# A sandwich layer with quantised attention: probabilities and attention result turned by DMA instead of on TensorE

**Trace summary.** How to read it: one execution, slowest core, us unless ns; L and a number is a source line. 1 busy time by engine, 2 the same in 40 slices (tenths; PEclk the granted TensorE clock), 3 DMA queues, 4 the chain that set the end, 5 groups by cost and what they waited for, 6 DMA issues and landing times.

```text
span 1671.4 us, 36140 instructions
## 1 busy us (share of the span) xinstructions
PE 1590.2 (95%) x10080; PEld 896.7 (54%) x10080; DVE 1343.2 (80%) x3108; ACT 978.0 (59%) x2390; POOL 826.4 (49%) x962
## 2 busy tenths in 40 slices
PE   5799999999999999999999999999999996999998
PEld 3455555555555555555555555555555553444543
DVE  7788888788878887888788878887888889667744
ACT  3566666566666666666666666666666673322311
POOL 4466555555555555555555555555555552101100
PEclk9899999999999999999999999999999998899999
DMA  7105100000000000000000000000000001010100
GB/s 244 51 27 110 43 27 26 27 26 27 26 27 26 26 26 27 26 26 26 27 26 26 27 27 26 26 27 27 26 26 27 1 10 30 13 45 20 38 26 26
DMA packets 25965, 57.55 MB, mean 34 GB/s; under 512 B 2784, under 2 KB 4544, under 8 KB 25792
## 3 DMA queue, kind: packets, MB, share of 16 engines
q1 hardware_dynamic: 23328, 51.07, 9.4%
q0 software_dynamic: 2464, 4.23, 1.4%
HBM read 55.32 MB, written 4.19 MB: 36 GB/s over the span
## 4 chain that ended last, share of the span: by engine, by line
PE 90%; DVE 4%; issue 3%; DMA 1%; ACT 1%; POOL 1%; SPq 0%; DVEq 0%; POOLq 0%; ACTq 0%
PE ps_p L683 9%; PE ps_p L684 8%; PE ps_p L685 8%; PE ps_t L735 8%; PE ps_p L707 7%; PE ps_p L708 6%; PE ps_o L748 4%; PE ps_o L750 4%; PE ps_o L749 4%; PE ps_s L720 4%; PE ps_s L722 4%; PE ps_s L721 4%; PE ps_s L909 3%; PE ps_s L910 3%; PE ps_p L923 2%
## 5 line engine op out<-in xcount | busy, mean ns | idle before, releaser
L409 POOL TENSOR_SCALAR prob<-prob,inv_sum 128x512 f32<-128x512 f32 (+3 forms) x512 | 295.7, 578 | 543.4 <-DVE inv_sum L1016 508.9
L1000 DVE SCALAR_TENSOR_TENSOR y<-ps_p,wo_scale,y 128x512 f32<-128x512 f32 x512 | 371.3, 745 | 83.2 <-PE ps_p L708 79.2
L536 ACT ACTIVATE pt_hi<-ps_t 128x512 f16<-128x512 f32 (+3 forms) x512 | 198.9, 434 | 236.1 <-PE ps_t L735 236.1
L527 ACT ACTIVATE prob<-prob,exp_bias 128x512 f32<-128x512 f32 (+3 forms) x512 | 280.7, 550 | 34.0 <-DVE exp_bias L1010 33.8
L683 PE MATMUL ps_p<-x_hi,w_hi 128*128 128x512 f16 x640 | 247.7, 387 | 15.0 <-issue 6.3
L684 PE MATMUL ps_p<-x_lo,w_hi 128*128 128x512 f16 x640 | 247.1, 386 | 0.0
L685 PE MATMUL ps_p<-x_hi,w_lo 128*128 128x512 f16 x640 | 246.7, 385 | 0.0
L1010 DVE CUSTOM_DVE_ANT_0 prob<-ps_s,mask 128x512 f32<-128x512 f32 (+3 forms) x512 | 228.5, 485 | 16.3 <-PE ps_s L722 13.7
L1022 DVE TENSOR_TENSOR pt_lo<-ps_t,pt_hi 128x512 f16<-128x512 f32 (+3 forms) x512 | 225.7, 483 | 0.0
L399 POOL TENSOR_TENSOR rot<-rot,swap 128x512 f32<-128x512 f32 x160 | 203.7, 1273 | 15.2 <-DVE rot L978 1.4
L396 POOL TENSOR_TENSOR swap<-swap,sin 128x512 f32<-128x512 f32 x160 | 203.5, 1272 | 10.9 <-DMA wo_scale<-o_scales 3.1
(11 more groups left out here) (111 smaller groups left out, 2934.0 us busy)
## 6 DMA issues: line engine op xcount, KB each, us to landing
w_code<-w_codes SPq DMA_DIRECT2D x36, 384.0 KB, 3.0
w_scale<-w_scales SPq DMA_DIRECT2D x36, 384.0 KB, 3.9
o_code<-o_codes SPq DMA_DIRECT2D x35, 256.0 KB, 2.7
swap<-x SPq DMA_DIRECT2D x16, 256.0 KB, 2.6
out<-z SPq DMA_DIRECT2D x16, 256.0 KB, 2.0
ffn_w<-x SPq DMA_DIRECT2D x3, 1024.0 KB, 9.4
ffn_w<-gate_t POOLq DMA_DIRECT2D x1, 1376.0 KB, 10.2
ffn_w<-up_t POOLq DMA_DIRECT2D x1, 1376.0 KB, 15.8
```

Of the source, the lines that this page charges most:

```text
L409: pool.tensor_scalar(t, t, inv_sum[:, hp, i:i + 1], P_UP, ALU.mult, ALU.mult).then_inc(norm_done, 1)
L527: act.activation(prob[:, hp, P_AT[i]:P_AT[i] + w], prob[:, hp, P_AT[i]:P_AT[i] + w], ACT.Exp, bias=exp_bias[:, hp, i:i + 1], scale=-1.0, a ...
L1000: dve.scalar_tensor_tensor(tile, ps_p[:, bank, :], scale, tile, ALU.mult, ALU.add).then_inc(o_add, 1)
```

**Timings so far.**

- time, median of 3: 1672.77 us
- profiled execution: time, span: 1673.2 us, 1671.4 us
- granted TensorE clock, mean: 0.988
- busy PE, DVE, ACT, POOL: 1590.2, 1343.2, 978.0, 826.4 us (95, 80, 59, 49%)
- DMA over the span: 57.55 MB, 34 GB/s
- heads between 600 and 1200 us: 57 executions, 10.5 us each
- chain that ended last: PE 90%, DVE 4%, issue 3%, DMA 1%, ACT 1%, POOL 1%

**Task.**

```python
x = x + layernorm(attn(layernorm(x)))
x = x + layernorm(ffn(layernorm(x)))
# attn: x is (4, 512, 512); 32 query heads, 8 key/value heads, head size 128
q = rope(h @ dequant(q_codes, q_scales)); k = rope(h @ dequant(k_codes, k_scales))
v = h @ dequant(v_codes, v_scales)              # w = (code - 8) * scale of a group of 128 rows
scores = q k^T * 128**-0.5, causal
out = softmax(scores) v                         # each k, v head serves 4 query heads
return out.reshape(b, s, 4096) @ dequant(o_codes, o_scales)
# ffn: silu(x Wg * sg) * (x Wu * su), then Wd * sd; 512 -> 1376 -> 512
```

**Patch.** The exponentials get a factor of 4096 through their bias and stay unnormalised. ScalarE writes their high half and GpSimd their low half, both 128x1280, and two transposing DMAs from the SyncE queue write `pt_hi` and `pt_lo`. `attend` now has the turned probabilities stationary and V moving, in 30 matmuls of 128 columns. Four ScalarE copies scale its row tiles by the inverse sums, ScalarE and GpSimd split the result, and two more DMAs turn it. The two halves of RoPE change places by two DMAs in place of two ScalarE copies, the product with the sine goes from GpSimd to VectorE and the low half from VectorE to GpSimd; dequantisation goes from GpSimd to VectorE. The output projection runs two heads behind, over a ring of four PSUM banks in place of two.

```diff
-        ps_t = psum("ps_t", [P, 2, 512])
-        ps_p = psum("ps_p", [P, 2, 512])
+        ps_p = psum("ps_p", [P, RING, 512])
...
+            def turn_p_hi(n, hp):
+                after(sp, oq_ps, n - 1)
+                sp.wait_ge(p_hid, n + 1)
+                sp.dma_start_transpose(pt_hi[:, hp, :, :], p_hi[:, :]).then_inc(pt_hi_in, 16)
+            def turn_p_lo(n, hp):
+                sp.wait_ge(p_lod, n + 1)
+                sp.dma_start_transpose(pt_lo[:, hp, :, :], p_lo[:, :]).then_inc(pt_lo_in, 16)
+            def turn_o(n, hp):
+                after(sp, o_ps, (n - 1) * KT)
+                sp.wait_ge(oq_hid, n + 1)
+                sp.dma_start_transpose(ot_hi[:, hp, :, :], o_hi[:, :]).then_inc(ot_hi_in, 16)
+                sp.wait_ge(oq_lod, n + 1)
+                sp.dma_start_transpose(ot_lo[:, hp, :, :], o_lo[:, :]).then_inc(ot_lo_in, 16)
...
+                for h in range(HG):                      # SyncE, one unit
+                    n = U * HG + h
+                    turn_p_hi(n, h % 2)
+                    ...swap_halves of the pieces made one head ago...
+                    turn_p_lo(n, h % 2)
+                    turn_o(n - 1, (h - 1) % 2)
...
-            def rotate(V, vpar, piece, acted, taken):
-                pool.tensor_tensor(swap[:, buf, :], swap[:, buf, :], sin[:, :], ALU.mult).then_inc(sin_done, 1)
-                pool.tensor_tensor(rot[:, buf, :], rot[:, buf, :], swap[:, buf, :], ALU.add).then_inc(rot_sum, 1)
-            def normalise(n, hp):
-                        pool.tensor_scalar(t, t, inv_sum[:, hp, i:i + 1], P_UP, ALU.mult, ALU.mult).then_inc(norm_done, 1)
+            def rope_add(V, vpar, piece, taken):
+                pool.tensor_tensor(rot[:, buf, :], rot[:, buf, :], swap[:, buf, :], ALU.add).then_inc(rot_sum, 1)
+            def rope_low(V, vpar, piece):
+                pool.tensor_tensor(lo, rot[:, buf, :], hi, ALU.subtract).then_inc(rot_lo, 1)
+            def p_low(n, hp):
+                pool.tensor_tensor(p_lo[:, :], prob[:, hp, :], p_hi[:, :], ALU.subtract).then_inc(p_lod, 1)
+            def o_low(n):
+                pool.tensor_tensor(o_lo[:, :], o_f[:, :], o_hi[:, :], ALU.subtract).then_inc(oq_lod, 1)
...
+            def p_high(n, hp):
+                act.activation(p_hi[:, :], prob[:, hp, :], ACT.Copy).then_inc(p_hid, 1)
+            def o_norm(n, hp):
+                for i in range(TT):
+                    act.activation(o_f[:, i * P:(i + 1) * P], ps_o[:, i * P:(i + 1) * P], ACT.Copy,
+                                   scale=inv_sum[:, hp, i:i + 1]).then_inc(oq_norm, 1)
+                act.activation(o_hi[:, :], o_f[:, :], ACT.Copy).then_inc(oq_hid, 1)
...
-            def transposes(n, hp, g):
-                        mm = pe.transpose(ps_t[:, bank, col + j * P:col + (j + 1) * P],
-                                          prob[:, hp, P_AT[i] + j * P:P_AT[i] + (j + 1) * P], ident[:, :])
-                    pe.matmul(o, vh, pt_hi[:, j, j * P:S], start=(j == 0), stop=False)
-                    pe.matmul(o, vh, pt_lo[:, j, j * P:S], start=False, stop=False)
-                    mm = pe.matmul(o, vl, pt_hi[:, j, j * P:S], start=False, stop=(j == TT - 1))
+            def attend(n, upar, hp, v_taken):
+                pe.wait_ge(pt_hi_in, 16 * (n + 1))
+                pe.wait_ge(pt_lo_in, 16 * (n + 1))
+                for i in ORDER:
+                    for j in range(i + 1):
+                        pe.matmul(o, ph, vh, start=(i == ORDER[0] and j == 0), stop=False)
+                        pe.matmul(o, ph, vl, start=False, stop=False)
+                        mm = pe.matmul(o, pl, vh, start=False, stop=(i == ORDER[-1]))
```

More of the change, by code:

```diff
@@ L52, with slot_sequence, place, bank_of @@
 NO_MINIMUM = 3.0e38
+EXP_UP = math.log(P_UP)
 GROUPS = ((3,), (2,), (1, 0))
+ORDER = (3, 2, 1, 0)
 NG = len(GROUPS)
+DONE = (1, 2, 4)
 S_AT = {3: (0, 0), 2: (1, 0), 1: (2, 0), 0: (2, 256)}
-T_AT = {3: (0, 0), 2: (1, 0), 1: (0, 0), 0: (0, 256)}
 P_AT = {3: 0, 2: 512, 1: 896, 0: 1152}
 PW = 1280
-DONE = (1, 2, 4)
-FULL = (("K",), ("V", "Q0"), ("Q1",), ("Q2", "Q3"))
+BLOCKS = PW // P
+RING = 4
+FULL = (("K", "V"), ("Q0", "Q1"), ("Q2",), ("Q3",))
 LAST = (("Y0",), ("Y1",), ("Y2", "X0"), ("Y3", "X1"))
 START = ("K", "V", "Q0", "Q1", "Q2", "Q3")
+ROPED = tuple(piece for piece in START if piece != "V")
+def slot_sequence(pieces):
+    return ("O0", "O1", "O2") + pieces + ("O3",)
 def sequence(slots):
[L76 to L92, removed]
+    return tuple(x for pieces in slots for x in slot_sequence(pieces))
+ENTRIES = len(sequence(FULL))
+def place(slots, h, name):
+    return sum(len(slot_sequence(p)) for p in slots[:h]) + slot_sequence(slots[h]).index(name)
+def bank_of(U_parity, e):
+    return (ENTRIES * U_parity + e) % RING
 def pieces_before(U):
@@ L100, in outs_before, with made, made_before, swaps_landed @@
 def outs_before(U):
[L102 to L112, removed]
+    return HG * KT * U - 2 * KT
+def made(U, r, h, slots):
+    return [(U + 1, 1 - r, piece, bank_of(r, place(slots, h, piece)), pieces_before(U) + START.index(piece) + 1)
+            for piece in slots[h] if piece[0] in "KVQ"]
+def made_before(U, r, h, slots):
+    return made(U, r, h - 1, slots) if h else made(U - 1, 1 - r, HG - 1, FULL)
 def rope_index(V, piece):
-    return (HG + 1) * V + (0 if piece == "K" else 1 + int(piece[1]))
+    return len(ROPED) * V + ROPED.index(piece)
+def swaps_landed(V, vpar, piece):
+    return 32 * ((rope_index(V, piece) >> 1) + 1)
 def after(eng, sem, value):
@@ L190, in layer @@
         q_lo = sb("q_lo", [P, HG, S], F16, att)
+        other = sb("other", [P, 2, S], F32, att)
         prob = sb("prob", [P, 2, PW], F32, att)
[L192 to L195, removed]
+        p_hi = sb("p_hi", [P, PW], F16, att)
+        p_lo = sb("p_lo", [P, PW], F16, att)
+        o_f = sb("o_f", [P, S], F32, att)
+        o_hi = sb("o_hi", [P, S], F16, att)
+        o_lo = sb("o_lo", [P, S], F16, att)
+        ot_hi = sb("ot_hi", [P, 2, TT, P], F16, att)
+        ot_lo = sb("ot_lo", [P, 2, TT, P], F16, att)
         cos = sb("cos", [P, S], F32, att)
@@ L198, in layer @@
         mask = sb("mask", [P, S], F32, att)
+        low = sb("low", [P, 2, TT], F32, att)
         exp_bias = sb("exp_bias", [P, 2, TT], F32, att)
@@ L249, in layer @@
         s_ps = sem("s_ps")
-        max_done = sem("max_done")
+        low_done = sem("low_done")
+        bias_done = sem("bias_done")
         exp_done = sem("exp_done")
         inv_done = sem("inv_done")
[L253 to L259, removed]
+        p_hid = sem("p_hid")
+        p_lod = sem("p_lod")
+        pt_hi_in = sem("pt_hi_in")
+        pt_lo_in = sem("pt_lo_in")
+        oq_ps = sem("oq_ps")
+        oq_norm = sem("oq_norm")
+        oq_hid = sem("oq_hid")
+        oq_lod = sem("oq_lod")
+        ot_hi_in = sem("ot_hi_in")
+        ot_lo_in = sem("ot_lo_in")
         o_ps = sem("o_ps")
@@ L301, in load_w @@
             def load_w(n, buf):
-                after(sp, w_prod, n - 1)
+                if isinstance(n, int) and n < KT + 2:
+                    after(sp, w_prod, n - 1)
+                else:
+                    sp.wait_ge(w_lod, n - 1)
                 sp.sem_inc(sp_passed)
@@ L334, in _ @@
             sp.dma_start(wo_scale[:, :, :], o_scales).then_inc(table_in, 16)
-            for m in range(2):
-                load_o(m, m)
+            load_o(0)
+            swap_halves(0, 0, "K")
             load_w(4, 0)
+            swap_halves(0, 0, "Q0")
             load_w(5, 1)
-            for m in range(2, 5):
-                load_o(m, m % 2)
+            swap_halves(0, 0, "Q1")
+            swap_halves(0, 0, "Q2")
             for t, src in ((gate_f, gate_s), (up_f, up_s)):
                 sp.dma_start(t[:, :], src).then_inc(sc_in, 16)
[L343 to L351, removed]
             def load_res(t):
@@ L355, in load_res, with unit @@
                 sp.dma_start(xres[:, t % 2, :], x[t // TT, (t % TT) * P:(t % TT + 1) * P, :]).then_inc(res_in[t % 2], 16)
-            sp.wait_ge(rot_sum, 5 * UNITS)
-            for t in range(TT):
-                load_res(t)
+            def unit(U, r, slots=FULL, first=False, more=True, last=False):
+                for h in range(HG):
+                    n = U * HG + h
+                    turn_p_hi(n, h % 2)
+                    if first and h == 0:
+                        swap_halves(0, 0, "Q3")
+                    else:
+                        for V, vpar, piece, bank, taken in made_before(U, r, h, slots):
+                            if piece != "V":
+                                swap_halves(V, vpar, piece)
+                    turn_p_lo(n, h % 2)
+                    if not (first and h == 0):
+                        turn_o(n - 1, (h - 1) % 2)
+                    if first:
+                        load_o(h + 1)
+                    elif h == 1 and not last:
+                        load_o(U + HG)
+                    if h == 1 and more:
+                        load_w(U + 6, r)
```

(152 more changed lines are left out.)

425 lines of the change are left out of this document (200 added, 225 removed).

**Outcome.** Faster: a run takes 2.4% less time than it did.

The kernel after took 1631.2 us (median of 4, 1628.2 to 1634.5) beside 1672.57 us before: ratio 0.9757, 95% interval [0.9732, 0.9782]. It is 41 us faster, 0.32 us for each of the 128 heads.

What follows compares the result with a forecast made beforehand. TensorE was taken to bound attention at 10.5 us a head; ten transposes (1.1 us) leave it, but GpSimd and the two-slot way hold a head at 9.9 us, saving 128 x 0.6 = 77 us: 1595 us, range 1540 to 1900.

Steps and rivals of the forecast that it cites:

- TensorE alone: Attention with TensorE as the only limit: a head would take 9.4 us, 128 heads save 141 us, about 1530 us.
- TensorE bounds the attention.: Attention before the change: TensorE's matmuls are 90% of the chain and a head takes 10.5 us.
- Ten transposes cost 1.1 us per head.: TensorE in attention: ten f32 transposes leave it per head; seven held it 0.77 us, so ten cost 1.1 us.
- Thirty matmuls of 128 columns cost nothing extra.: Attention products on TensorE: the same 3840 columns in 30 matmuls, one every 0.06 us, at no extra cost.
- GpSimd needs 3.2 us for the low half of the probabilities, 1.3 for the result's.: GpSimd per head: these two plus 3.2 us RoPE, together 7.7 us, or 9.6 us when rotating two pieces.
- A head takes 9.7 to 10 us, 9.9 us.: Attention time per head after the change: at 9.9 us it saves 128 x 0.6 = 77 us, giving 1595 us.
- the way of a head through two slots: Scores through exponentials, high half, low half and turning DMA to products: needs 18 to 20 us of two slots.
- 896 KB are 7.0 us of the queue, which fits.: Four turning DMAs per head in one queue, at the plain rate of 384 KB in 3.0 us.
- The rival that the prediction named: Turns over 1.5 times plain cost, or SyncE held issuing: queue sets 12 us per head, 1860 us; slower's chance 0.46.

**Why the prediction was right in direction and 36 us too low.**

**Main cause of the outcome.** The transposes' 1.1 us per head left TensorE, which bounded the kernel, and 0.71 us per head came back as TensorE waiting, mostly for the turned probabilities. With the turning DMAs of the probabilities left out the kernel took 1539.65 us instead of 1631.2 us; with all turning DMAs replaced by plain ones of the same bytes it took 1544.35 us. TensorE alone would have allowed about 1530 us, so nearly the whole loss lies in what a turning DMA costs more than a plain one. It costs more in two places, and each by itself gives back more than half of the 87 us between the kernel with turning and the one with plain DMAs: plain copies in pieces of 256 bytes, which cost the DMA engines more, gave 1594.95 us, and plain copies with SyncE held about 0.55 us longer for each gave 1592.7 us. The two overlap, and no run divides the 87 us between them.

The forecast gave faster a chance of 0.50 and slower one of 0.46, so it hardly chose a direction; that the sign came out right says little for it.

**"TensorE bounds the attention."** Right: busy 97.6% of the stretch from 200 to 1300 us before (1073.08 of 1100). With every transpose doubled the kernel grew by 92.6 us.

**"Ten transposes cost 1.1 us per head."** Right as time at the engine (fourteen in 1.52 us in the doubled kernel), too high as a rate of exchange: doubling them cost 0.72 us per head, and stalls that were already between TensorE's instructions took up at least part of the rest. Moving them off TensorE was worth nearly the 1.1 us once their replacement was cheap: with plain DMAs in place of the turning ones the kernel took 128 us less than before, 1.0 us per head.

**"Thirty matmuls of 128 columns cost nothing extra."** Right but for 0.04 us: 1.67 us per head for 1.63 us at full clock.

**"GpSimd needs 3.2 us for the low half of the probabilities, 1.3 for the result's."** Slightly high, 2.71 and 1.16 us. GpSimd was 68% busy between 200 and 1300 us, 6.9 us of a head where the prediction counted 7.7. It isn't the bound, but its fixed order matters: once the turns are cheap, the scores wait for its low half of the rotated query (32.4 us in 1100 us of the kernel with plain copies, by the waits view).

**"A head takes 9.7 to 10 us, 9.9 us."** This is the term that was off, in size: between 600 and 1200 us a head took 10.15 to 10.2 us, and the saving over all was 0.32 us per head where 0.6 us was forecast. The prediction gave the way of a head through two slots 18 to 20 us; two slots took 20.3 us. Two things were missing from the count. SyncE issues in program order, and every turn held it 1.2 to 1.35 us, every swap about 0.55 us: 2 x 1.35 + 2 x 1.21 + 2.5 x 0.55 = 6.5 us of a 10.2 us head by the usual lengths. All its issues in the trace add up to 798 of 1100 us. And in the slot with two rotated pieces, one of four, four swaps stand ahead of the turn of the low half, which in one case read from the trace was ready 3.7 us before it went out. With the swaps moved ahead of the turn of the high half, and nothing else changed, the kernel took 1605.57 us. Part of that gain may have come another way: GpSimd's wait for the swapped halves fell from 118.9 to 9.3 us in 1100.

**"896 KB are 7.0 us of the queue, which fits."** The number was met by luck. The prediction took the landing time of plain loads and left out the swaps; what agrees with it is engine time with the swaps in it. The queue's share of 16 engines grew from 9.4% of 1671.4 us to 65.7% of 1631.3 us, which is (1071.8 - 157.1) / 128 = 7.1 us per head. "It fits" was the wrong conclusion: at a share of 0.80 capacity that fits on average didn't bring a tile in time. In the case just named the turned low half landed after 5.1 us, where the median is 3.5. The rival that the prediction named (a turn dearer than a plain copy, SyncE held while it issues) was at work in both of its halves, but gave back 87 us of the gain, not more than all of it.

The Trainium skill, "Advanced Engine Details and Errata", X-Bar Transpose (TRN2), says that transposing DMAs are as fast as regular ones. The traces don't agree for this shape: 320 KB landed in 3.5 us turned and 2.4 us plain, and the queue's DMA engine time was 1072 us with turns and 667 us with plain copies of the same bytes. Of the 1.1 us to landing 0.9 are SyncE's issue, so behind the issue the two do land about equally fast (about 2.1 and 2.0 us). The Trainium skill, "VectorE: DVE Perf Modes", The three transpose paths, gives 1309 ns for one 128x128 bf16 block by DMA. Ten of them one after the other would be 13 us, an estimate from the page; the trace has 3.5 us for ten f16 blocks in one transfer.

**Not settled.** The low clock after some long waits is seen in the trace (0.54 in one case), and no run isolates its price. The first sixteen heads lost about 10 us against the kernel before, and TensorE was busy 64.3 us of the first 100 us where it was 71.8 us; what makes the start slower no run shows.

**What to carry to other kernels.**

Work that leaves the bounding engine pays only as far as its replacement arrives in time: follow one tile from where it is ready to where it is used, through the queue that issues its transfer, and count what stands ahead of it there, not only the bytes. Count a DMA's issue time on its queue like an instruction of an engine, and put transfers that have long been ready ahead of a turn that still has to wait for its data. Look at what the issuing engine waits for: one that hardly ever waits may itself be the bound. To see what a transfer costs a kernel, run it with a cheaper one of the same bytes before trying better orders.

**What the runs showed of the hardware.**

- A turning DMA held SyncE for 1.21 us at 128 KB and 1.35 us at 320 KB; a plain one of either size for about 0.5 us.
- The turns moved in small packets (483,040 packets under 512 bytes in the kernel after, 474,848 in the one with plain pieces of 256 bytes), and cost more DMA engine time than plain pieces of that size. The queue's time over 16 engines was 43.3% of 1540.9 us, 667 us, with plain copies, 55.6% of 1593.2 us, 886 us, with pieces of 256 bytes, and 1072 us with turns.
- Thirty stationary loads of 128x128 with only 128 moving columns each ran at 0.056 us per matmul, so the loads, 0.10 us each, were hidden behind the matmuls before them even at that size.
- After 3.36 us without work TensorE's granted clock was 0.54 in the thirty products that followed, and they took 3.1 us. Of twelve waits of about 2 us or more between 200 and 1300 us, four were followed by products of 2.3 to 3.1 us and eight by products of 1.67 us; one of the four came after 1.97 us, one of the eight after 2.99 us.
